# Attention and expert layer on eight cores: queries of rounds 2 and 3 scaled, rotated and projected in another order

**Profiler page.** How to read it: one execution, slowest core, us unless ns; L and a number is a source line. 1 busy time by engine, 2 the same in 40 slices (tenths; PEclk the granted TensorE clock), 3 DMA queues, 4 the chain that set the end, 5 groups by cost and what they waited for, 6 DMA issues and landing times.

```text
span 135.4 us, 2823 instructions; the slowest of 8 cores (133.6 to 135.4 us)
## 1 busy us (share of the span) xinstructions
PE 125.1 (92%) x900; PEld 106.5 (79%) x900; DVE 98.1 (72%) x363; ACT 88.2 (65%) x241; POOL 39.3 (29%) x69
## 2 busy tenths in 40 slices
PE   6798667799999999999999999999999999999990
PEld 6587556587887967987797798779699998999880
DVE  0858899596987987968996567866156997369832
ACT  3205997896969799987699789689315751088010
POOL 5426912306053180081049600000812000720000
PEclk9999999999999999999999999999999999999999
DMA  3999300201102020020003000200300000000001
GB/s 96 182 291 322 125 5 6 79 2 34 44 6 78 1 66 17 6 63 15 0 1 80 5 0 5 76 5 1 78 0 5 0 0 0 0 5 0 22 19 39
DMA packets 9198, 6.01 MB, mean 44 GB/s; under 512 B 1248, under 2 KB 8288, under 8 KB 9184
## 3 DMA queue, kind: packets, MB, share of 16 engines
q1 hardware_dynamic: 8624, 5.45, 14.6%
q10 hardware_dynamic: 560, 0.39, 0.9%
HBM read 5.54 MB, written 0.29 MB: 43 GB/s over the span
## 4 chain that ended last, share of the span: by engine, by line
PE 68%; ACT 10%; DVE 6%; issue 4%; POOL 4%; DMA 4%; SPq 0%; DVEq 0%; ACTq 0%
PE psum L1111 13%; PE psum L1095 10%; PE psum L1152 8%; PE psum L1153 7%; PE psum L1154 7%; PE psum L1081 6%; ACT probs L886 6%; PE psum L1083 5%; DMA first_w<-in_first_w 4%; PE psum L1121 3%; PE psum L1063 3%; PE psum L1032 3%; DVE q_sin L498 2%; POOL q_rot L323 2%; ACT probs_T L895 2%
## 5 line engine op out<-in xcount | busy, mean ns | idle before, releaser
L886 ACT ACTIVATE probs<-probs,neg_max 128x128 f32<-128x128 f32 (+3 forms) x64 | 35.2, 555 | 5.3 <-DVE neg_max L557 5.3
L557 DVE CUSTOM_DVE_ANT_0 probs<-psum,mask 128x128 f32<-128x128 f32 (+3 forms) x64 | 28.8, 487 | 9.3 <-PE psum L1083 8.8
L895 ACT ACTIVATE probs_T<-psum 128x256 f32<-128x256 f32 (+3 forms) x32 | 22.2, 695 | 4.2 <-PE psum L1095 4.0
L1081 PE MATMUL psum<-k_hi,q_split 128*128 128x256 f32 (+2 forms) x64 | 22.8, 368 | 1.8 <-DVE q_split L517 1.2
L1095 PE MATMUL psum<-ident,probs 128*128 128x128 f32 x160 | 22.8, 273 | 0.4 <-ACT probs_T L895 0.3
L1111 PE MATMUL psum<-probs_T,v 128*64 128x256 f32 (+1 forms) x192 | 20.6, 352 | 0.0
L1095 PEld LDWEIGHTS psum<-ident,probs 128*128 128x128 f32 x160 | 18.6, 141 | 2.3 <-issue 1.1
L1083 PE MATMUL psum<-k_lo,q_split 128*128 128x256 f32 (+2 forms) x64 | 19.9, 322 | 0.0
L1111 PEld LDWEIGHTS psum<-probs_T,v 128*64 128x64 f32 x192 | 12.4, 136 | 7.1 <-issue 2.0
L1081 PEld LDWEIGHTS psum<-k_hi,q_split 128*128 128x128 f32 x64 | 12.0, 188 | 4.6 <-issue 2.8
L322 POOL TENSOR_TENSOR q_rot<-q_cos,q_sin 128x256 f32<-128x256 f32 x6 | 4.4, 729 | 34.1 <-DVE q_sin L498 34.1
(11 more groups left out here) (174 smaller groups left out, 280.9 us busy)
## 6 DMA issues: line engine op xcount, KB each, us to landing
inv_wide<-inverses SPq DMA_DIRECT2D x16, 128.0 KB, 3.2
wo<-in_wo SPq DMA_DIRECT2D x1, 512.0 KB, 8.3
inverses<-inv_turned SPq DMA_DIRECT2D x32, 1.0 KB
late_wq<-in_late_wq SPq DMA_DIRECT2D x1, 256.0 KB, 6.3
w_gate<-in_w_gate SPq DMA_DIRECT2D x1, 256.0 KB, 9.0
w_up<-in_w_up SPq DMA_DIRECT2D x1, 256.0 KB, 8.5
b_gate<-in_b_gate SPq DMA_DIRECT2D x1, 256.0 KB, 8.7
b_up<-in_b_up SPq DMA_DIRECT2D x1, 256.0 KB, 8.8
```

The source lines that it names most:

```text
L557: nc.vector.tensor_tensor_reduce(out=probs[s][:, h, 0:(i + 1) * P], in0=scores(n)[:, h, 0:(i + 1) * P], in1=mask[:, S - (i + 1) * P:], sca ...
L886: nc.scalar.activation(at, at, ACT.Exp, bias=neg_max[:, s, h:h + 1], scale=-1.0, accum_out=row_sum[:, s, h:h + 1]).then_inc(exp_done, 1)
L895: nc.scalar.activation(probs_T[r % 2][:, 2 * p:2 * p + 2, 0:i + 1, l * P:(l + 1) * P], turned(m).rearrange("p h (j q) -> p h j q", q=P), A ...
L1081: nc.tensor.matmul(out, q, k_hi[:, 0:seen_keys(i)], start=h == 0 or not together, stop=False, skip_group_check=True)
```

**Old kernel.**

| what | value |
|---|---|
| device time, median of 3 | 138.35 us (137.61 to 139.51) |
| profiled execution: its own time | 137.22 us |
| profiled execution: span of the slowest core | 135.4 us (cores 133.6 to 135.4) |
| granted TensorE clock, slowest core | 1.000 |
| busy TensorE / VectorE / ScalarE / GpSimd | 92% / 72% / 65% / 29% |

**Computes.**

```python
# x: (8, 512, 128), one batch entry per core; 16 heads of 64, one shared key/value head; 8 experts, top 2
q = layernorm(x) @ Wq;  k, v = split(layernorm(x) @ Wkv)
q = rope(q) * 64 ** -0.5;  k = rope(k)            # t * cos + rotate_half(t) * sin
sim = q @ k.T, causal
attn = softmax(sim - rowmax(sim))
x = x + (attn @ v) @ Wo
# then: x = x + experts(layernorm(x)), top-2 routing, common weights plus a rank-16 part per expert
```

**Modification.** The queries of round 2 are projected at step 3 into another PSUM bank (the one of the mixed heads), not at step 4. Those of rounds 2 and 3 are scaled on VectorE right behind the maxima of steps 4 and 8, ahead of a reciprocal and of the flip of the inverses. VectorE does the first half of their rotation, GpSimd only the second. The heads of round 0 are scaled at step 9 and projected at step 10, not at 8 and 9, and both products with the values of round 1 come at step 11. The first of the two low parts of round 1's queries comes ahead of the maxima of step 2, not behind them; the low part of the late keys is made at step 11, not at step 3.

```diff
@@ -68,6 +68,16 @@
     return r, s, l, p, HT * (r // COUPLES) + l
 
 
+def heads_late(r):
+
+    return r == 2
+
+
+def rotations(r):
+
+    return min(r + 1, COUPLES) * 2 + max(0, r + 1 - COUPLES)
+
+
 def seen_keys(i):
 
     return max((i + 1) * P, WIDE)
@@ -193,7 +203,8 @@
         queries, mixed = psum[:, 6, :], psum[:, 7, :]
 
         first_queries = [queries[:, 0:HS], xnT_ps[:, 0:HS]]
-        projected = [psum[:, 1 if r == 1 else 6, :] for r in range(ROUNDS)]
+
+        projected = [psum[:, {1: 1, 2: 7}.get(r, 6), :] for r in range(ROUNDS)]
 
         def scores(n):
 
@@ -318,7 +329,7 @@
 
                 pool.wait_ge(q_scaled, r + 1)
                 wait_reuse(pool, q_turned, r)
-                if r > 1:
+                if r >= COUPLES:
                     pool.tensor_tensor(q_rot[:, :, 0:HALF], q_cos[:, :, 0:HALF], q_sin[:, :, HALF:DH], ALU.add)
                 pool.tensor_tensor(q_rot[:, :, HALF:DH], q_cos[:, :, HALF:DH], q_sin[:, :, 0:HALF], ALU.add) \
                     .then_inc(q_rotated, 1)
@@ -488,7 +499,7 @@
                 dve.wait_ge(rope_scaled, HT * (r // COUPLES + 1))
                 dve.wait_ge(q_in_psum, r + 1)
                 if r > 0:
-                    dve.wait_ge(q_rotated, r + 2)
+                    dve.wait_ge(q_rotated, rotations(r - 1))
                 q, q_c, q_s = (t.rearrange("p (l m d) -> p l m d", l=HT, d=DH) if len(t.shape) == 2 else
                                t.rearrange("p (l m) d -> p l m d", l=HT)
                                for t in (projected[r], q_cos[:, :, :], q_sin[:, :, :]))
@@ -508,14 +519,20 @@
                 nc.vector.tensor_tensor(q[0:DH, 1, at], first_queries[l][DH:P, :], q[DH:P, 1, at].bitcast(fp32),
                                         ALU.subtract).then_inc(q_ready, 1)
 
+            def split_head_queries(r, h):
+
+                q = q_split[r % 2]
+                dve.wait_ge(q_high, 2 * r + 3 + h)
+                if h == 0:
+                    nc.vector.tensor_tensor(q[DH:P, 0, :], queries[0:DH, :], q[0:DH, 0, :].bitcast(fp32),
+                                            ALU.subtract)
+                else:
+                    nc.vector.tensor_tensor(q[0:DH, 1, :], queries[DH:P, :], q[DH:P, 1, :].bitcast(fp32),
+                                            ALU.subtract).then_inc(q_ready, 1)
+
             def split_queries(r):
-
-                q = q_split[r % 2]
-                dve.wait_ge(q_high, 2 * r + 3)
-                nc.vector.tensor_tensor(q[DH:P, 0, :], queries[0:DH, :], q[0:DH, 0, :].bitcast(fp32), ALU.subtract)
-                dve.wait_ge(q_high, 2 * r + 4)
-                nc.vector.tensor_tensor(q[0:DH, 1, :], queries[DH:P, :], q[DH:P, 1, :].bitcast(fp32),
-                                        ALU.subtract).then_inc(q_ready, 1)
+                for h in range(2):
+                    split_head_queries(r, h)
 
             def rotate_first_half(r):
 
@@ -739,24 +756,34 @@
             split_first_queries(1)
             for n in range(STEPS):
                 r, s, l, p, i = step_of(n)
-                if s == 0 and r >= 2:
+                if s == 0 and r >= 2 and not heads_late(r):
                     scale_heads(r - 2)
+                if n == 2:
+                    split_head_queries(1, 0)
                 row_max(n)
+                if n == ROUND_STEPS:
+                    scale_queries(2)
+                    rotate_first_half(2)
+                if n == 2 * ROUND_STEPS:
+                    scale_queries(3)
+                    rotate_first_half(3)
                 if n > 0:
                     row_reciprocal(n - 1)
                 if s == 0 and r >= 1:
                     flip_inverse(r - 1)
-                if s == 0 and 1 <= r < ROUNDS - 1:
+                if s == 0 and 3 <= r < ROUNDS - 1:
                     scale_queries(r + 1)
-                if s == 1 and r >= 2:
+                if s == 1 and heads_late(r):
+                    scale_heads(r - 2)
+                if s == (2 if heads_late(r) else 1) and r >= 2:
                     add_to_x(r - 2)
                 if s == 2 and 1 <= r < ROUNDS - 1:
                     split_queries(r + 1)
                 if n == 0:
                     rotate_first_half(1)
                 if n == 2:
-                    split_queries(1)
-                if n == 3:
+                    split_head_queries(1, 1)
+                if n == 2 * ROUND_STEPS + 3:
                     split_keys(1)
 
                 if r == COUPLES + 1 and s == 2:
@@ -1052,11 +1079,11 @@
                 last.then_inc(k_turned, 1)
 
             def transpose_queries(r):
-                pe.wait_ge(q_rotated, r + 3 if r > 0 else 2)
-
-
-                if r == 1:
-                    pe.wait_ge(q_ready, 2)
+                pe.wait_ge(q_rotated, rotations(r))
+
+
+                if 1 <= r <= 2:
+                    pe.wait_ge(q_ready, r + 1)
                 for s in range(ROUND_STEPS):
                     l, p = divmod(s, 2)
                     out = first_queries[l][:, p * P:(p + 1) * P] if r == 0 else queries[:, s * P:(s + 1) * P]
@@ -1289,11 +1316,9 @@
                     transpose_queries(1)
                 if n == 3:
                     turn_keys(1)
-                if r == 1 and s == 0:
-                    pe.wait_ge(wq_loaded[1], 16)
-                if s == 0 and 1 <= r < ROUNDS - 1:
+                if s == 0 and 2 <= r < ROUNDS - 1:
                     project_queries(r + 1)
-                if s == 1 and r >= 2:
+                if s == 1 and r >= 2 and not heads_late(r):
                     project_heads(r - 2)
                 if s == 2 and 1 <= r < ROUNDS - 1:
                     transpose_queries(r + 1)
@@ -1301,12 +1326,18 @@
                     rank_inputs(0)
                 if n >= 2:
                     turn_probs(n - 2)
+                if n == 3:
+                    pe.wait_ge(wq_loaded[1], 16)
+                    pe.wait_ge(late_k_copied, 1)
+                    pe.wait_ge(v_ready, 2)
+                    project_queries(2)
+                if s == 2 and heads_late(r):
+                    project_heads(r - 2)
                 if n == ROUND_STEPS + 2:
                     pe.wait_ge(wo_loaded, 16)
 
-                    pe.wait_ge(late_k_copied, 1)
-                    pe.wait_ge(v_ready, 2)
-                if s == 2 and r >= 1:
+                    pe.wait_ge(q_scaled, 3)
+                if s == (3 if heads_late(r) else 2) and r >= 1:
                     mix_values(r - 1, 0)
                 if s == 3 and r >= 1:
                     mix_values(r - 1, 1)
```

**Estimate beforehand.** TensorE was taken as nearly always busy from 19.5 us, so its idle time in rounds 1 to 3 decides: -0.5 + 0.5 + 1.0 = +1.0 us on 138.35 us, giving 139.4 us, range 137.0 to 140.9.

**After the run.** Slower: a run takes 0.85% more time than it did.

The changed kernel took 139.06 us (138.30 to 140.56, 20 runs), the kernel before 138.23 us (137.29 to 139.75, 20 runs). The ratio is 1.0085, 95% interval 1.0060 to 1.0109: slower by 0.85%, about 1.17 us, inside 2% and clear of noise. The ratio is taken over the fast runs of both kernels alone; the two medians by themselves stand 0.83 us apart. The profiled execution's span was 137.2 us on its slowest core, 135.4 us before.

What follows compares the result with a forecast made beforehand.

Steps and rivals of the forecast that it cites:

- slack of about 0.4 us: Round 1's inverses, flip to heads: 6.56 us in the kernel before, spreading DMA issued late and 3.2 us to landing.
- Round 1, forecast -0.5 us: TensorE's gaps before step 4 and round 2's transposes shrink, against a later step 4; step 8 about 0.5 us earlier.
- Round 2, forecast +0.5 us: Head projection, moved behind round 3's transposes, no longer fills the gap and waits for heads scaled late: +0.5 us.
- Round 3, forecast +1.0 us: Flip of round 1's inverses about 2 us later; heads before step 12's maxima make VectorE and round 4's queries wait: +1.0 us.
- The strongest way out, 136.4 us,: High part and spread inverses come in time, round 1's two gaps close by about 2 us, nothing given back; no chance stated.

**Why the prediction was right, and where its sum was off.**

**The main cause was named and holds.** The change loses because VectorE flips round 1's softmax inverses behind the scaling and half rotation of round 3's queries. The flip came 2.06 us later after the start of step 8 (3.54 instead of 1.48 us), and the inverses need 5.9 to 7.0 us from the flip, through HBM and back, until the heads can be scaled by them. All eight cores then waited 0.3 to 1.4 us in front of the heads of round 1; behind these stand the maxima and the scaling of round 4's queries, and TensorE idled 1.16 to 1.34 us before round 4's transposes (0.22 to 0.45 us before the change). With that flip alone put back ahead of the scaling the ratio fell from 1.0085 to 1.0008 (0.9968 to 1.0048); with the flip alone made late in the kernel before, it was 1.0115 (1.0061 to 1.0169). The way from flip to use was 5.9 to 6.1 us on the even cores and 6.5 to 7.0 us on the odd ones; the forecast's slack of about 0.4 us was read on an even core, and an odd one had none or next to none.

**Overall.** 139.4 us and a slower kernel were forecast from 138.35, +1.0 us; 139.06 us was measured against 138.23, by the ratio of 1.0085 about +1.2 us. That the total came so close is in part luck: by rounds the differences are -0.69 + 0.14 + 1.30 + 0.41 = +1.16 us, and a cost put too high in round 2 makes up for one put too low in round 3 and one left out in round 4.

**Round 1, forecast -0.5 us: measured -0.69 us.** The projection of round 2's queries filled TensorE's gap before step 4 and one GpSimd rotation left the path, as was said, against an early low part that delays step 4. Step 4 started 0.57 us later, because VectorE waited 1.07 us for ScalarE's high part and held back the maxima of step 2; the transposes came at 23.70 us (23.5 forecast, 24.40 before). With this low part alone put back behind the maxima, step 8 came 0.56 us sooner and the ratio was 1.0030 (1.0002 to 1.0057). The 0.73 us of GpSimd that leave the path were worth less: the rotation left to it took 0.96 us instead of 0.73, while VectorE's half ran at the same time.

**Round 2, forecast +0.5 us: measured +0.14 us on the mean, the step that was mis-sized.** The sum had the head projection wait some 0.5 us for heads scaled late. TensorE did idle 0.66 us before round 3's transposes, with the projection no longer in that gap, but the projection itself hardly waited: on the slowest core the scaled heads were ready at 31.90 us, and it began at 31.96 us, right behind the transposes. On the six cores that had not waited for a DMA in the kernel before, round 2 became 0.3 us longer. What the sum also left out is that the other two of the eight cores had lost 0.5 to 1.0 us in the kernel before, because the inverses of round 0 were late for step 8; at step 9 no core waits for them. With the flips of steps 4 and 8 put back early and the heads moved back to step 8, seven cores waited up to 2.07 us, and round 2 took 8.44 us against 8.35 us with the later heads, so the moved heads about earn what they cost. (That kernel's ratio of 1.0048, 1.0015 to 1.0082, comes mostly from round 1, 0.66 us longer there because the scaling of round 2's queries stands behind step 4's flip.)

**Round 3, forecast +1.0 us: measured +1.30 us.** The DMA wait was there as forecast, and it is nearly the whole of it: with the flip alone made late in the kernel before, round 3 grew by 1.21 us (7.87 to 9.08 us, on the mean of the cores). The low part of the late keys, which now stands right in front of the heads of round 1 and was in no term of the sum, ends before the inverses land and so costs nothing much while the flip is late. It shows when the flip is early: the gap before round 4's transposes then stayed at 0.76 us, and with the low part of the keys also back at step 3 it was 0.43 us and round 3 took 8.06 us, but the same 0.3 us came back in round 1. What makes the last 0.2 us over the 7.87 us of the kernel before was not tested.

**Round 4, not in the sum: measured +0.41 us.** On five of eight cores the heads of round 2 waited for the DMA too, by 0.2 to 1.1 us; in the kernel before none did. That the late heads of round 1 push this wait along is not shown, and one run speaks against it: with the flip and the first low part both put back, seven cores did not wait for the inverses of round 1, and yet all eight waited for those of round 2. The time from that flip to the heads was hardly shorter on the cores that did not wait (6.4 to 6.5 us, before 6.5 to 6.6 us). What differs is the transfer: on the five cores that waited, the heads came 3.8 to 5.2 us after the issue of the spread, one round earlier 3.5 to 4.1 us. Why it lands later there stays open. This is the chain of waits of the changed kernel on its slowest core, start us, us and what, from that next flip on:

```profile
38.34 0.22 DVE inv_turned L590
...
38.58 0.27 SPq L289
...
39.82 1.41 DMA inverses<-inv_turned
...
41.24 0.58 SPq L294
...
41.87 3.69 DMA inv_wide<-inverses
```

It ends where the heads of round 2 start, at 45.58 us, 7.2 us behind the flip, of which the two transfers take 5.1 us. The Trainium skill, "DMA: Bandwidth & Descriptors", section "Two DMAs through the same engine are not ordered", says that a transfer that reads what another wrote must wait for the first one's completion semaphore before it is issued. This trace shows the order and its price here: the spread is issued 2.7 us behind the first of the four stores (38.58 to 41.24 us), 0.01 us after the last of them has landed (41.23 us), and the second of its two transfers takes 3.7 us to land.

**The strongest way out, 136.4 us,** needed the high part and the spread inverses in time and nothing given back. With the flip of step 8 and the first low part of round 1's queries both put back, the kernel ended at a ratio of 0.9978 (0.9944 to 1.0013). Round 1's two gaps did close by 1.65 us there (from 1.24 and 1.45 us to 0.38 and about 0.66 us) and step 8 came 1.25 us sooner than in the kernel before, but round 2 gave back 0.33 us, with 1.1 us idle before round 3's transposes, round 3 gave back 0.54 us and round 4 0.46 us.

**What to carry to other kernels.**

Before an operation moves ahead of another in an engine's list, ask what the one that is passed starts elsewhere: a flip of 0.2 us started 6 to 7 us of DMA with hardly any slack, and its delay by 2 us made round 3, four steps later, 1.3 us longer. Where the transfer has no slack, start it first and put the compute behind it: for the flip of step 8 that took the ratio from 1.0085 to 1.0008. It is no rule for every flip: at step 4 the changed kernel leaves the flip behind the scaling and its consumer has one more step, and no core waits; with the flip of step 4 first and the consumer a step earlier again, step 8 came 0.66 us later and seven cores waited. A consumer of such a transfer that has one more step to spare takes its differences from core to core off the path.

**What the runs showed of the hardware.**

The same GpSimd rotation, 128x256 fp32 from two SBUF operands, took 0.96 us when VectorE's half rotation of the same tiles began just ahead of it (0.95 to 0.96 us in rounds 1 and 2 on all eight cores of the changed kernel) and 0.71 to 0.75 us otherwise. The timeline after, VectorE and GpSimd in round 2, and GpSimd alone in round 3:

```profile
30.05 0.42 DVE L541 TENSOR_TENSOR q_rot<-q_cos,q_sin 128x256 f32<-128x256 f32 x1
30.09 0.96 POOL L334 TENSOR_TENSOR q_rot<-q_cos,q_sin 128x256 f32<-128x256 f32 x1 [5.68 <-DVE q_sin L509]
...
40.51 0.72 POOL L334 TENSOR_TENSOR q_rot<-q_cos,q_sin 128x256 f32<-128x256 f32 x1
```

The Trainium skill, "SBUF — State Buffer", section "Who interferes with whom", says that a VectorE instruction with two SBUF inputs contends with a GpSimd instruction that reads SBUF. The rows agree in direction: GpSimd took 0.23 us longer beside a VectorE instruction of 0.42 us, and VectorE, which had begun 0.04 us earlier, lost nothing. In these rows the one that begins later is the one that loses. In the kernel before on core 1, GpSimd's rotation began first, 0.39 us ahead; here it was VectorE's that took 0.20 us longer:

```profile
14.93 0.72 POOL L323 TENSOR_TENSOR q_rot<-q_cos,q_sin 128x256 f32<-128x256 f32 x1
...
15.32 0.62 DVE L524 TENSOR_TENSOR q_rot<-q_cos,q_sin 128x256 f32<-128x256 f32 x1
```

The way of the inverses through HBM differed from core to core by over a microsecond in one execution, with the same program and the same bytes: from flip to heads 5.9 to 7.0 us for the inverses of round 1 and 6.7 to 7.6 us for those of round 2, on the cores where the heads waited. Half a microsecond of this goes by the number of the core. The changed kernel's four stores and its spread for round 1, first on core 0, then on core 1:

```profile
29.30 1.28 SPq L289 DMA_DIRECT2D inverses<-inv_turned  x4
31.47 1.24 SPq L294 DMA_DIRECT2D inv_wide<-inverses  x2
```

```profile
30.82 1.66 SPq L289 DMA_DIRECT2D inverses<-inv_turned  x4
33.49 1.23 SPq L294 DMA_DIRECT2D inv_wide<-inverses  x2
```

Core 0 issued the four stores in 1.28 us and the spread 2.17 us behind the first of them, core 1 in 1.66 and 2.67 us. All even cores are like core 0 and all odd cores like core 1, for the inverses of rounds 1 and 2 in all eight profiled kernels (1.28 to 1.30 and 1.66 to 1.68 us). So in the changed kernel the heads of round 1 waited 0.3 to 0.4 us on the even cores and 0.9 to 1.4 us on the odd ones. Why the odd cores issue more slowly, no run shows.
